# Weight tiles loaded in 16 KB rows through double slots and a five-tile ring

## The edit

The down weights are stored in pairs of tiles, so that one load of 2 MB has 128 rows of 16 KB. Such pairs go through four double slots: two in the ring, two in the part of x_sb that the second wave of chunks 2 and 3 will take later. The loads of those two parts of x therefore wait for tiles 30 and 32 to be used. The last pair is loaded as two halves. The up weights are laid out by partition first; their loads go round a ring of five tiles in parts of two, two and one tile, and a part waits until all its tiles have been used. One more up tile (twelve instead of eleven) is made before the up products. The stores of the last chunk have 8, 4, 2 and 2 batch entries instead of seven of 2 and two of 1 (an entry is 2 KB of a row). The scratch for dynamic DMA goes from 8192 to 1024.

```diff
-RING = 4
+RING = 5
+BOTH = 2 * TILE
+DOUBLES = TILES // 2
+DOUBLE_SLOTS = 4
+PARTS = [(0, 2), (2, 2), (4, 1)]
+SPARE = slice(WAVES[1][0], WAVES[1][0] + BOTH // SEQ)
+LAST_STORES = [(0, 8), (8, 4), (12, 2), (14, 2)]
...
-        ring = sbuf("ring", [P, RING, TILE])
+        ring = sbuf("ring", [P, RING * TILE])
...
+        doubles = [ring[:, 0:BOTH], ring[:, BOTH:2 * BOTH]]
+        doubles += [x_sb[:, c, SPARE, :].rearrange("p b l -> p (b l)") for c in (2, 3)]
...
-            def load_tile(g):
-                if g >= RING:
-                    sp.wait_ge(generated, g - RING + 1)
-                src = wdd[g] if g < TILES else wdu[g - TILES]
-                sp.dma_start(ring[:, g % RING, :], src).then_inc(tile_loaded[g % RING], 16)
+            def load_double(d):
+                if d >= DOUBLE_SLOTS:
+                    sp.wait_ge(generated, 2 * (d - DOUBLE_SLOTS) + 2)
+                slot = doubles[d % DOUBLE_SLOTS]
+                if d < DOUBLES - 1:
+                    sp.dma_start(slot, wdd[d]).then_inc(double_loaded[d % DOUBLE_SLOTS], 16)
...
+            def load_up(k):
+                at, n = PARTS[k % RING // 2]
+                if k >= RING:
+                    sp.wait_ge(generated, TILES + k + n - RING)
+                elif at < 4:
+                    sp.wait_ge(generated, TILES - 2 * DOUBLE_SLOTS + at + 2)
+                n = min(n, TILES - k)
+                sp.dma_start(ring[:, at * TILE:(at + n) * TILE].rearrange("p (t n) -> p t n", t=n),
+                             wdu[:, k:k + n, :]).then_inc(part_loaded[at // 2], 16)
...
+            load_x(1, 0)
+            load_up(0)
+            load_x(1, 1)
+            load_up(2)
+            sp.wait_ge(generated, TILES - 2)
+            load_x(1, 2)
+            load_up(4)
+            sp.wait_ge(generated, TILES)
+            load_x(1, 3)
+            load_up(5)
...
-            act.wait_ge(generated, 2 * TILES - RING)
+            act.wait_ge(generated, 2 * TILES - RING + 1)
...
-            for b in range(0, BATCH - PAIR, PAIR):
-                store(DCH - 1, b, PAIR)
-            for b in range(BATCH - PAIR, BATCH):
-                store(DCH - 1, b, 1)
+            for b, n in LAST_STORES:
+                store(DCH - 1, b, n)
...
-        "wdd": lay(wdd.reshape(TILES, COND, TILE)),
-        "wdu": lay(wdu.reshape(TILES, COND, TILE)),
+        "wdd": lay(wdd.reshape(DOUBLES, 2, COND, TILE).transpose(0, 2, 1, 3).reshape(DOUBLES, COND, BOTH)),
+        "wdu": lay(wdu.reshape(TILES, COND, TILE).transpose(1, 0, 2)),
```

More of the change, by code:

```diff
@@ L32, in g_at @@
     if c == 0:
-        return TILES + 11 + k if 11 + k < 2 * CH_TILES else 0
+        return TILES + 12 + k if 12 + k < 2 * CH_TILES else 0
     return TILES + (c + 1) * CH_TILES + k if c < DCH - 1 else 0
@@ L67, in build @@
         small_loaded = sem("small_loaded")
-        tile_loaded = [sem(f"tile_loaded{n}") for n in range(RING)]
+        part_loaded = [sem(f"part_loaded{n}") for n in range(len(PARTS))]
+        double_loaded = [sem(f"double_loaded{n}") for n in range(DOUBLE_SLOTS)]
+        half_loaded = sem("half_loaded")
         x_loaded = [[sem(f"x_loaded{w}_{c}") for c in range(DCH)] for w in range(len(WAVES))]
@@ L86, in load_x @@
                 sp.dma_start(x_sb[:, c, b0:b1, :], xw[w][c]).then_inc(x_loaded[w][c], 16)
-            def load_tile(g):
-                if g >= RING:
-                    sp.wait_ge(generated, g - RING + 1)
-                src = wdd[g] if g < TILES else wdu[g - TILES]
-                sp.dma_start(ring[:, g % RING, :], src).then_inc(tile_loaded[g % RING], 16)
+            def load_double(d):
[4 more added lines that the diff above has]
+                    sp.dma_start(slot, wdd[d]).then_inc(double_loaded[d % DOUBLE_SLOTS], 16)
+                else:
+                    sp.dma_start(slot[:, 0:TILE], wdd[d][:, 0:TILE]).then_inc(half_loaded, 16)
+                    sp.dma_start(slot[:, TILE:BOTH], wdd[d][:, TILE:BOTH])\
+                        .then_inc(double_loaded[d % DOUBLE_SLOTS], 16)
@@ L95, in _ @@
             for c in range(DCH):
-                for k in range(CH_TILES):
-                    if k == CH_TILES - 2:
+                for d in range(c * DOUBLES // DCH, (c + 1) * DOUBLES // DCH):
+                    if d == (c + 1) * DOUBLES // DCH - 1:
                         load_x(0, c)
[L100 to L113, removed]
+                    load_double(d)
+            load_x(1, 0)
[8 more added lines that the diff above has]
+            load_up(5)
@@ L115, in _, with generate_from @@
+            load_x(2, 0)
+            load_up(7)
+            load_x(2, 1)
+            load_up(9)
+            load_x(2, 2)
+            load_up(10)
+            load_x(2, 3)
+            load_up(12)
+            load_up(14)
+            for lap in range(3, (TILES + RING - 1) // RING):
+                for at, n in PARTS:
+                    if lap * RING + at < TILES:
+                        load_up(lap * RING + at)
         @block.tensor
         def _(pe):
-            def generate(g):
-                pe.wait_ge(tile_loaded[g % RING], 16 * (g // RING + 1))
+            def generate_from(g, tile):
@@ L122, in generate, with generate_down @@
                     last = nc.tensor.matmul(gen_ps[g % GEN_BANKS][QUAD * j:QUAD * j + QUAD, :], cond_t,
-                                            ring[:, g % RING, j * BANK:(j + 1) * BANK], start=True, stop=True)
+                                            tile[:, j * BANK:(j + 1) * BANK], start=True, stop=True)
                 last.then_inc(generated, 1)
+            def generate_down(g):
+                d, half = g // 2, g % 2
+                if g == TILES - 2:
+                    pe.wait_ge(half_loaded, 16)
+                elif half == 0 or g == TILES - 1:
+                    pe.wait_ge(double_loaded[d % DOUBLE_SLOTS], 16 * (d // DOUBLE_SLOTS + 1))
+                generate_from(g, doubles[d % DOUBLE_SLOTS][:, half * TILE:(half + 1) * TILE])
+            def generate(g):
+                k = g - TILES
+                pe.wait_ge(part_loaded[k % RING // 2], 16 * (k // RING + 1))
+                generate_from(g, ring[:, k % RING * TILE:(k % RING + 1) * TILE])
             def down(w, c, b):
@@ L149, in _ @@
                 for k in range(CH_TILES):
-                    generate(c * CH_TILES + k)
+                    generate_down(c * CH_TILES + k)
                     if c > 0 and 1 <= k <= ACC_BANKS:
@@ L156, in down_chunk, with generate_up @@
                     down(w, c, b)
+            def generate_up(k, n):
+                for g in range(TILES + k, TILES + k + n):
+                    generate(g)
             down_chunk(0, 3)
-            generate(TILES)
             down_chunk(1, 0)
-            generate(TILES + 1)
+            generate_up(0, 2)
             down_chunk(1, 1)
-            generate(TILES + 2)
-            generate(TILES + 3)
+            generate_up(2, 2)
             down_chunk(1, 2)
-            generate(TILES + 4)
-            generate(TILES + 5)
+            generate_up(4, 1)
             down_chunk(1, 3)
[L170 to L173, removed]
+            generate_up(5, 2)
+            down_chunk(2, 0)
+            generate_up(7, 2)
+            down_chunk(2, 1)
+            generate_up(9, 1)
+            down_chunk(2, 2)
+            generate_up(10, 2)
+            down_chunk(2, 3)
             for c in range(DCH):
@@ L216, in _ @@
             make_base(1)
-            for k in range(11):
+            for k in range(12):
                 up_weights(k // CH_TILES, k % CH_TILES)
@@ L250, in _ @@
                     store(c, b, GROUP)
-            for b in range(0, BATCH - PAIR, PAIR):
-                store(DCH - 1, b, PAIR)
-            for b in range(BATCH - PAIR, BATCH):
-                store(DCH - 1, b, 1)
-            act.wait_ge(out_stored, 16 * (2 * BATCH // GROUP + (DCH - 2) * BATCH // GROUP + BATCH // PAIR + 1))
+            for b, n in LAST_STORES:
+                store(DCH - 1, b, n)
+            act.wait_ge(out_stored, 16 * (2 * BATCH // GROUP + (DCH - 2) * BATCH // GROUP + len(LAST_STORES)))
 def kernel(x, cond_256, L0_cond_Wd, L0_cond_bd, L0_cond_Wu, L0_cond_bu, L0_cond_Wdd, L0_cond_bdd,
@@ L284 @@
         arrays[f"x{w}"] = lay(by_chunk[:, :, b0:b1, :])
-    nc = bacc.Bacc("TRN2", target_bir_lowering=False, num_devices=1, dynamic_dma_scratch_size=8192)
+    nc = bacc.Bacc("TRN2", target_bir_lowering=False, num_devices=1, dynamic_dma_scratch_size=1024)
     args = [nc.dram_tensor(n, a.shape, mybir.dt.from_np(a.dtype), kind="ExternalInput").ap()
```

## The computation

```python
dWd = ((h_lang @ Wdd.T + bdd) * DELTA_SCALE).reshape(B, BN, D)   # B=16, BN=128, D=512
dWu = ((h_lang @ Wdu.T + bdu) * DELTA_SCALE).reshape(B, D, BN)   # Wdd, Wdu: 65536 x 128
Wd_b = Wd + dWd
Wu_b = Wu + dWu
down = relu(einsum('bld,bnd->bln', x, Wd_b) + bd)                # x: 16 x 512 x 512
up = einsum('bln,bdn->bld', down, Wu_b) + bu
return x + up
```

## The kernel as it stood

| | before |
|---|---|
| time, median of 3 runs | 249.1 us (248.95 to 250.18) |
| profiled execution, its own time | 248.96 us |
| its span | 247.2 us |
| PE busy | 199.3 us (81%) |
| DVE busy | 128.9 us (52%) |
| ACT busy | 11.8 us (5%) |
| bytes moved | 101.86 MB, mean 412 GB/s |
| packets of queue 1 (loads) | 10,944, 82.0% of 16 engines |
| packets of queue 10 (stores, small loads) | 2,736, 17.2% of 16 engines |

### Its profile

One profiled execution on the slowest core, in us unless ns is written; L12 is line 12 of the kernel. 1 busy time (PEld: TensorE's weight loads), 2 busy tenths in 40 slices (PEclk: granted clock), 3 DMA queues, 4 the chain that ended last, 5 costly groups with the idle time before them and its releaser, 6 DMA issues.

```text
span 247.2 us, 1950 instructions
## 1 busy us (share of the span) xinstructions
PE 199.3 (81%) x768; PEld 56.3 (23%) x768; DVE 128.9 (52%) x194; ACT 11.8 (5%) x17; POOL 0.2 (0%) x4
## 2 busy tenths in 40 slices
PE   0575587656857783889999999999999999999950
PEld 0000011110111110133333333323322222224420
DVE  0165255426442652222244223499898899998860
ACT  0000000000000000061002400400000000000000
POOL 0000000000000000000000000000000000000000
PEclk9999559979995998599999999999999999999995
DMA  6999999999999999999999999999999999999997
GB/s 246 427 423 424 422 422 420 424 423 422 421 424 420 416 426 418 424 424 424 430 414 424 423 423 420 373 404 374 427 423 428 428 424 420 411 440 426 422 410 290
DMA packets 13689, 101.86 MB, mean 412 GB/s; under 512 B 1648, under 2 KB 1648, under 8 KB 2800
## 3 DMA queue, kind: packets, MB, share of 16 engines
q1 hardware_dynamic: 10944, 83.89, 82.0%
q10 hardware_dynamic: 2736, 17.85, 17.2%
HBM read 84.95 MB, written 16.78 MB: 412 GB/s over the span
## 4 chain that ended last, share of the span: by engine, by line
PE 52%; DMA 43%; DVE 1%; issue 0%; SPq 0%
DMA ring<-wdd 34%; PE main_ps L132 18%; PE main_ps L144 18%; PE gen_ps L122 17%; DMA ring<-wdu 9%; DVE x_sb L226 0%; DVE turned L193 0%; DVE neck L200 0%; SPq L93 0%
## 5 line engine op out<-in xcount | busy, mean ns | idle before, releaser
L122 PE MATMUL gen_ps<-ring,small_sb 128*32 128x512 f32 x512 | 79.2, 702 | 37.7 <-DMA ring<-wdd 29.9
L193 DVE STREAM_TRANSPOSE turned<-gen_ps 128x512 f32<-128x512 f32 x64 | 45.8, 716 | 94.6 <-PE gen_ps L122 94.5
L132 PE MATMUL main_ps<-x_sb,neck 128*128 128x512 f32 x128 | 64.9, 637 | 1.5 <-DVE neck L200 1.5
L144 PE MATMUL main_ps<-neck,wu 128*128 128x512 f32 x128 | 60.5, 609 | 0.0
L226 DVE SCALAR_TENSOR_TENSOR x_sb<-main_ps,small_sb,x_sb 128x512 f32<-128x512 f32 x64 | 45.9, 744 | 2.3
L122 PEld LDWEIGHTS gen_ps<-ring,small_sb 128*32 128x32 f32 x512 | 11.1, 115 | 98.4 <-DMA ring<-wdd 64.7
L132 PEld LDWEIGHTS main_ps<-x_sb,neck 128*128 128x128 f32 x128 | 22.6, 194 | 44.7 <-issue 39.5
L144 PEld LDWEIGHTS main_ps<-neck,wu 128*128 128x128 f32 x128 | 22.6, 189 | 38.2 <-issue 21.6
L200 DVE SCALAR_TENSOR_TENSOR wu<-turned,base 128x256 f32<-128x256 f32 x32 | 19.2, 601 | 1.1
L200 DVE SCALAR_TENSOR_TENSOR neck<-turned,base 128x256 f32<-128x256 f32 x32 | 18.9, 590 | 1.1
L242 ACT ACTIVATE neck<-main_ps,small_sb 128x512 f32<-128x512 f32 x16 | 10.5, 689 | 38.7 <-PE main_ps L132 38.7
## 6 DMA issues: line engine op xcount, KB each, us to landing
ring<-wdd SPq DMA_DIRECT2D x32, 1024.0 KB, 10.9
ring<-wdu SPq DMA_DIRECT2D x32, 1024.0 KB, 10.6
x_sb<-x SPq DMA_DIRECT2D x8, 1536.0 KB, 14.2
out<-x_sb ACTq DMA_DIRECT2D x4, 2048.0 KB, 13.4
x_sb<-x SPq DMA_DIRECT2D x4, 1024.0 KB, 15.5
out<-x_sb ACTq DMA_DIRECT2D x4, 1024.0 KB, 10.1
out<-x_sb ACTq DMA_DIRECT2D x7, 512.0 KB, 9.1
wu<-bases ACTq DMA_DIRECT2D x1, 1024.0 KB, 10.0
```

The source lines that it names most:

```text
L122: last = nc.tensor.matmul(gen_ps[g % GEN_BANKS][QUAD * j:QUAD * j + QUAD, :], cond_t, ring[:, g % RING, j * BANK:(j + 1) * BANK], start=Tr ...
L132: mm = nc.tensor.matmul(main_ps[b % ACC_BANKS][:, :], neck[:, b, c * NECK:(c + 1) * NECK], x_sb[:, c, b, :], start=(c == 0), stop=(c == DC ...
L144: nc.tensor.matmul(main_ps[acc_bank_of_up(u)][:, :], wu[:, c % 2, b, :], neck[:, b, :], start=True, stop=True).then_inc(up_done, 1)
L193: nc.vector.transpose(turned[:, g % GEN_BANKS, :], gen_ps[g % GEN_BANKS][:, :])\
```

## A guess before measuring

The prediction took transfers to bound the kernel from first load to last store: 249.1 us, less 2.4 for a higher rate, plus 0.3 for returning idle DMA, gives 247.0 us, range 244.6 to 249.8.

## On the chip

Slower: a run takes 0.52% more time than it did.

The changed kernel takes 250.97 us (median of 22 runs, 250.36 to 252.0), the kernel before 249.8 us in the same comparison (median of 22, 248.33 to 251.63). The ratio is 1.0052, with a 95% interval of 1.0034 to 1.0069: slower by half a per cent. The profiled execution has a span of 249.2 us, against 247.2 us before.

What follows compares the result with a forecast made beforehand.

Steps and rivals of the forecast that it cites:

- Transfers bound the kernel from first to last: Whole kernel: DMA engines busy in nearly every slice at 420 to 427 GB/s; TensorE works half the first hundred microseconds.
- Rows of 16 KB bring some 2.4 us by a higher rate: All 64 weight tiles, 67.1 MB: longer rows raise the rate from 424 GB/s, 1.1 to 3.7 us less, say 2.4.
- Some of the gain may come back as idle DMA; I take 0.3 us off: Behind 110 us: TensorE, nearly full, frees the up ring two tiles at a time, so 0.3 us of gain is lost.
- Neither the deeper buffering nor the changed waits have idle DMA time to remove: Whole kernel: DMA engines are already busy nearly everywhere, so these two changes gain nothing; only the rate can move.
- The strongest way to end slower: Up weights: rows 256 KB apart cost 4% of 79 us, down weights gain nothing: 252 us; slower by over 0.5%: 0.18.
- A last store of 512 KB is hidden by the queue: End of kernel: the last store grows from 256 to 512 KB, 0.6 us at 424 GB/s, hidden while a queue stands.

## Afterwards

### Why the prediction was wrong

The prediction said 247.0 us, faster, with a range of 244.6 to 249.8; the time is 250.97 us, slower by 0.52%. The main cause is the wait of the merged loads of up weights: a load of two tiles is held until both of its slots are free, and holding loads back like that costs about 3.6 us by itself.

**Transfers bound the kernel from first to last: right.** When two kernels ended their products at the same 237.6 to 237.8 us but one moved 1.14 MB less from 190 to 220 us (415, 372 and 378 GB/s against 424, 422 and 433), their spans differed by 3.1 us (247.1 and 244.0). A reading beside it was off: in the first 100 us TensorE was busy for 63% and not for half; the sum doesn't use it.

**Rows of 16 KB bring some 2.4 us by a higher rate: right in kind and near in size, where it can be seen.** The stretch of down weights from 62 to 74 us rose from 423 to 430 GB/s; over the whole of 10 to 100 us it is 427 against 422, which on all 67.1 MB would be some 1.8 us (an estimate). At 110 us the changed kernel was 0.49 MB ahead (1.2 us), at 170 us 1.05 MB (2.5 us). At 170 us the lead holds other things too: the fifth tile, and a dip of the rate that the kernel before has behind it by then.

**"Some of the gain may come back as idle DMA; I take 0.3 us off": this step failed, and it is the main cause.** A load of two tiles waits until both slots are free. TensorE needs 2.9 us a tile, so one free slot stands empty for 2.9 us. Between 190 and 220 us the changed kernel moved 410, 361 and 342 GB/s, where the same kernel with its up tiles loaded one by one, each as soon as its own slot in the ring of five is free, holds 424, 422 and 433. The difference is 1.66 MB, 3.9 us at 425 GB/s. With these single loads the kernel took 245.86 us, 0.989 of the kernel before; the same single loads held back until all slots of their pair were free took 249.58 us, 1.004 of it. That wait alone thus costs about 3.6 us (0.0146 x 249, give or take 1 us by the two intervals), twelve times the term of the prediction, and makes the difference between a faster and a slower kernel. What else a pair is, the gain of its longer rows included, leaves 0.4 us (1.0037 to 1.0052), within the noise. Two late pairs loaded into room elsewhere, so that they wait for no tile, with rows and pairs kept, took 247.72 us (0.996).

The term was too small, and "idle" was only part of it. From 190 to 220 us the DMA shares of the changed kernel are 0.99, 0.91 and 0.98, those with single loads 1.01, 1.01 and 1.02: that is about 1.6 us of idle engines. The rest of the 3.9 us was lost while the engines were busy with packets that took longer. The single loads held back show both as well (shares 1.02, 0.95 and 1.01 at 415, 372 and 378 GB/s). Why packets take longer once loads are released late stays open.

A further 1.4 us or so (392 and 398 against 424 and 426 GB/s) was lost at 160 to 180 us. The late release alone is not the reason there, as the single loads held back ran at 425 and 424.

**"Neither the deeper buffering nor the changed waits have idle DMA time to remove": wrong in both directions.** The changed waits created such time. And the kernel before had time to give: five single slots instead of four, and nothing else but the scratch that makes room for them, took 246.81 us, 0.992 of the kernel before, with the same bytes and rows. The prediction took the share for the rate ("almost everywhere") and passed over three slices of the kernel before, 373, 404 and 374 GB/s at 155 to 173 us under a DMA share of 9 tenths or more. Whether the five slots gain their 2.0 us there is not shown: the one execution of theirs that was traced, 3 us slower than the others, still ran at 357 GB/s from 160 to 170 us. With single up loads in a ring of five, behind down weights in 16 KB rows, that stretch has no dip (420, 424 and 426 GB/s from 150 to 180 us).

**The strongest way to end slower was put on the wrong part.** It was to be rows 256 KB apart in DRAM, at 252 us. With each part laid out as one solid block the kernel took 250.62 us, 1.007 of the kernel before and so no faster than the changed one (1.0074 with an interval of 1.0047 to 1.0102, against 1.0034 to 1.0069); the layout is not the cause. The price of 4% on the up weights was thus put on the layout, while the late release cost about as much (3.6 us of 79). The Trainium skill, "DMA: Bandwidth & Descriptors", section "Latency and other measured facts", tells of copies between tensors in HBM that slow down where the row pitch is a large power of two, with figures for 512 KiB and for larger ones. No cost of a pitch of 256 KB is seen in these two runs.

**A last store of 512 KB is hidden by the queue: nothing speaks against it.** With the old, smaller last stores the changed kernel took 251.73 us, so the larger ones were no cost.

What stays open: how much the 16 KB rows bring beside the fifth tile (246.81 us with the fifth tile alone, 245.86 us with single up loads, 16 KB down rows and large last stores; the intervals 0.9878 to 0.9958 and 0.9864 to 0.9918 overlap); whether the larger last stores help; why packets take longer in the second dip; and what in the pairs makes the first one.

### What to carry to other kernels

When loads are merged, count the room, not only the bytes: a load of two tiles starts when its second slot is free, and in a ring of five this cost more (3.6 us) than the rows gain. Ask how long the queue lasts at the pace of the engine that frees the slots (here 2.9 us a tile, against 2.5 us to load one) while nothing else fills it; here the stores behind the first chunk couldn't, as they are held until 60 of the 64 tiles have been used. Read the line of GB/s beside the DMA share: a rate 10% low under a share of 9 tenths or more is time that may be won, before the change as well as after. Here single loads in a ring of five ran at 420 to 426 GB/s from 150 to 180 us, where the kernel before fell to 372.

### What the runs showed of the hardware

The time of a packet in these traces grows almost in step with its row. Durations of single load packets, from the records of the two traces:

```
row of a load   before, 5th percentile / median   after, 5th percentile / median
 8 KB           309 / 312 ns                      309 / 312 ns
12 KB           460 / 464 ns                      460 / 464 ns
16 KB           -                                 611 / 614 ns
```

Two rows of 8 KB take 618 to 624 ns, one of 16 KB 611 to 614: 1.1 to 1.6% less, which by this estimate is what 16 KB rows had to give: 1.8 to 2.5 us of the 159 us that 67.1 MB of weights need. The Trainium skill, "DMA: Bandwidth & Descriptors", section "Where 436 GB/s comes from", puts the ceiling of the ports at 435.2 GB/s. The 430 GB/s of the down weights lie just under it; no run here shows the ceiling itself. Short stretches read above it where their share reads above one as well (442 GB/s at 1.03 over 5 us of the kernel before): a packet counts whole in the stretch in which it starts.

The DMA share stood at 0.98 while the rate was 342 GB/s (210 to 220 us of the changed kernel), since packets took longer there: the loads moved 2.22 MB in 69.5% of the 16 engines' time (111 us), that is 0.82 us for 16 KB where the median packet needs 0.61. With single loads released at once the rate over the same 10 us was 433 at a share of 1.02. So a share near one does not show that the engines are at their rate.
